# Row maxima of attention from a key difference, and small phases folded together, in a two-layer graph, LSTM and attention kernel

## What was changed

Where both groups of keys of a unit, a and b, lie below the diagonal (192 of the 320 units), TensorE computes q(ka - kb) in place of q ka, ScalarE takes the Relu of it into SBUF, and one VectorE instruction adds the 512 scores q kb and takes the maximum: max(a, b) = b + max(0, a - b). The differences ka - kb are made in the heads phase for three pairs of groups. Norm3 and rms1 become one phase that works out the second variance from the first; the masks are made by GpSimd in that phase; three loads of weights move into the norm phases.

```diff
+def normalise_twice(nc, T):
...
+            s.done(nc.vector.tensor_tensor(tmp[:, :], mv[:, :, 1], inv[0][:, :], ALU.mult))
+            s.done(nc.vector.tensor_tensor(tmp[:, :], tmp[:, :], inv[0][:, :], ALU.mult))
+            nc.vector.tensor_scalar(var[1][:, :], tmp[:, :], 1e-6, None, ALU.add).then_inc(var_ready, 1)
...
+            for t in range(TPG):
+                rows(t)
+            inverse_root(1)
+            dve.wait_ge(loaded, 16)
+            for t in range(NT):
+                if t + TPG < NT:
+                    rows(t + TPG)
+                dve.wait_ge(rows_ready, t + 1)
+                nc.vector.scalar_tensor_tensor(out=T.h1[:, t, :], in0=T.xn[:, t, :], scalar=inv[1][:, t:t + 1],
+                                               in1=T.ln_w[:, :], op0=ALU.mult, op1=ALU.mult).then_inc(scaled_ready, 1)
...
+            nc.gpsimd.memset(T.future_keys[:, :, :], 0.0).then_inc(zeroed, 1)
+            nc.gpsimd.memset(T.past_queries[:, :, :], 0.0).then_inc(zeroed, 1)
...
 def split_heads(nc, T):
...
+                    nc.vector.tensor_tensor(d[:, :], k[(g - 1) % 3][:, :], k[g % 3][:, :], ALU.subtract).then_inc(d_ready, 1)
+                    dve.wait_ge(d_ready, p + 1)
+                    nc.vector.tensor_copy(d_high[:, :], d[:, :]).then_inc(d_high_ready, 1)
+                    dve.wait_ge(d_high_ready, p + 1)
+                    nc.vector.tensor_tensor(d_low[:, :], d[:, :], d_high[:, :], ALU.subtract).then_inc(d_low_ready, 1)
...
 def row_maxima(nc, T):
...
+        doubled = [2 * c + 1 < g for g, k, h, c in units]
...
+                if doubled[u]:
+                    nc.tensor.matmul(sc[u % 3][:, 0, :], T.qs[h][0:K, t * P:(t + 1) * P], T.kd[h // 2][0:K, c * G:(c + 1) * G],
+                                     start=True, stop=True)
+                    nc.tensor.matmul(sc[u % 3][:, 1, :], T.qs[h][0:K, t * P:(t + 1) * P],
+                                     T.ks[h // 2][0:K, (2 * c + 1) * G:(2 * c + 2) * G],
+                                     start=True, stop=True).then_inc(scored, 1)
+                    continue
...
-                nc.vector.reduce_max(part[:, k % 2, h, c:c + 1], sc[u % 3][:, 0:w, :].rearrange("p a s -> p (a s)"),
-                                     AX.X).then_inc(reduced, 1)
+                if doubled[u]:
+                    m = more[(sum(doubled[:u + 1]) - 1) % 3][:, :]
+                    nc.vector.tensor_tensor_reduce(out=m, in0=m, in1=sc[u % 3][:, 1, :], scale=1.0, scalar=LOWEST, op0=ALU.add, op1=ALU.max,
+                                                   accum_out=part[:, k % 2, h, c:c + 1]).then_inc(reduced, 1)
+                else:
+                    nc.vector.reduce_max(part[:, k % 2, h, c:c + 1], sc[u % 3][:, 0:w, :].rearrange("p a s -> p (a s)"),
+                                         AX.X).then_inc(reduced, 1)
...
+                nc.scalar.activation(more[n % 3][:, :], sc[u % 3][:, 0, :], ACT.Relu).then_inc(more_ready, 1)
...
-def make_masks(nc, T):
...
-            load(nc, "neigh", (T.neigh_w[:, :], D["neigh_w"]))
-            normalise(nc, "norm2", T, T.x, T.xn, T.xn_t)
+            normalise(nc, "norm2", T, T.x, T.xn, T.xn_t, load=(T.neigh_w[:, :], D["neigh_w"]))
...
-                load(nc, "ln1", (T.ln_w[:, :], D["ln1"].broadcast_to([P, P])))
-                normalise(nc, "rms1", T, T.xn, T.h1, T.xn_t, rms_weight=T.ln_w, eps=1e-6)
+                normalise_twice(nc, T)
...
-                load(nc, "ln2", (T.ln_w[:, :], D["ln2"].broadcast_to([P, P])))
-                normalise(nc, "rms2", T, T.xn, T.h2, T.xn_t, rms_weight=T.ln_w, eps=1e-6)
+                normalise(nc, "rms2", T, T.xn, T.h2, T.xn_t, rms_weight=T.ln_w, eps=1e-6,
+                          load=(T.ln_w[:, :], D["ln2"].broadcast_to([P, P])))
```

More of the change, by code:

```diff
@@ L118, in _, with normalise @@
                                     base=0, pattern=[[-1, P]], channel_multiplier=1).then_inc(made, 1)
-def normalise(nc, name, T, src, dst, dst_t, rms_weight=None, eps=1e-5, tiles=NT):
+def normalise(nc, name, T, src, dst, dst_t, rms_weight=None, eps=1e-5, tiles=NT, load=None):
     with Phase(nc, name) as ph:
@@ L133, in normalise, with _ @@
         rows_ready, transposed, copied = ph.sem("rows_ready"), ph.sem("transposed"), ph.sem("copied")
+        loaded = ph.sem("loaded")
         block = ph.block()
+        @block.sync
+        def _(sp):
+            if load is not None:
+                sp.dma_start(*load).then_inc(loaded, 16)
+                sp.wait_ge(loaded, 16)
         @block.vector
@@ L159, in _ @@
             s.done(nc.vector.reciprocal(inv[:, :], tmp[:, :]))
+            if rms_weight is not None:
+                dve.wait_ge(loaded, 16)
             for t in range(tiles):
@@ L185, in _ @@
                 nc.scalar.copy(dst_t[:, g * G:(g + 1) * G], tp[g % 2][:, :]).then_inc(copied, 1)
-def load(nc, name, *pairs):
-    with Phase(nc, f"load_{name}") as ph:
-        loaded = ph.sem("loaded")
+def normalise_twice(nc, T):
+    with Phase(nc, "norm3") as ph:
+        stats = ph.sb("stats", [P, NT, 6])
+        mv = ph.sb("mv", [P, NT, 2])
+        var, root, inv = ([ph.sb(f"{n}{i}", [P, NT]) for i in range(2)] for n in ("var", "root", "inv"))
+        tmp = ph.sb("tmp", [P, NT])
+        tp = [ph.ps(f"tp{i}", [P, G]) for i in range(2)]
+        loaded, chain, var_ready, root_ready = (ph.sem(n) for n in ("loaded", "chain", "var_ready", "root_ready"))
+        rows_ready, scaled_ready, transposed, copied = (ph.sem(n) for n in ("rows_ready", "scaled_ready", "transposed", "copied"))
+        zeroed, made = ph.sem("zeroed"), ph.sem("made")
         block = ph.block()
@@ L194, in _, with inverse_root, rows @@
         def _(sp):
-            for dst, src in pairs:
-                sp.dma_start(dst, src).then_inc(loaded, 16)
-            sp.wait_ge(loaded, 16 * len(pairs))
+            sp.dma_start(T.ln_w[:, :], T.D["ln1"].broadcast_to([P, P])).then_inc(loaded, 16)
+            sp.wait_ge(loaded, 16)
+        @block.vector
+        def _(dve):
+            s = Steps(dve, chain)
+            def inverse_root(i):
+                dve.wait_ge(root_ready, i + 1)
+                s.done(nc.vector.reciprocal(inv[i][:, :], root[i][:, :]))
+                s.done(nc.vector.tensor_tensor(tmp[:, :], var[i][:, :], inv[i][:, :], ALU.mult))
+                s.done(nc.vector.tensor_tensor(tmp[:, :], tmp[:, :], root[i][:, :], ALU.add))
+                s.done(nc.vector.tensor_scalar(tmp[:, :], tmp[:, :], 0.5, None, ALU.mult))
+                s.done(nc.vector.reciprocal(inv[i][:, :], tmp[:, :]))
+            for t in range(NT):
+                s.mark(nc.vector.bn_stats(stats[:, t, :], T.x[:, t, :]))
+            s.sync()
+            for t in range(NT):
+                s.mark(nc.vector.bn_aggr(mv[:, t, :], stats[:, t, :]))
+            s.sync()
+            nc.vector.tensor_scalar(var[0][:, :], mv[:, :, 1], 1e-5, None, ALU.add).then_inc(var_ready, 1)
+            dve.wait_ge(var_ready, 1)
+            inverse_root(0)
+            s.done(nc.vector.tensor_tensor(tmp[:, :], mv[:, :, 1], inv[0][:, :], ALU.mult))
+            s.done(nc.vector.tensor_tensor(tmp[:, :], tmp[:, :], inv[0][:, :], ALU.mult))
+            nc.vector.tensor_scalar(var[1][:, :], tmp[:, :], 1e-6, None, ALU.add).then_inc(var_ready, 1)
+            dve.wait_ge(var_ready, 2)
+            def rows(t):
+                nc.vector.tensor_scalar(T.xn[:, t, :], T.x[:, t, :], mv[:, t, 0:1], inv[0][:, t:t + 1],
+                                        ALU.subtract, ALU.mult).then_inc(rows_ready, 1)
+            for t in range(TPG):
+                rows(t)
+            inverse_root(1)
+            dve.wait_ge(loaded, 16)
+            for t in range(NT):
+                if t + TPG < NT:
[3 more added lines that the diff above has]
+                                               in1=T.ln_w[:, :], op0=ALU.mult, op1=ALU.mult).then_inc(scaled_ready, 1)
@@ new lines, in _ @@
+        @block.tensor
+        def _(pe):
+            for g in range(NG):
+                pe.wait_ge(scaled_ready, TPG * (g + 1))
+                if g >= 2:
+                    pe.wait_ge(copied, g - 1)
+                for k in range(TPG):
+                    last = nc.tensor.transpose(tp[g % 2][:, k * P:(k + 1) * P], T.h1[:, TPG * g + k, :], T.ident[:, :])
+                last.then_inc(transposed, 1)
+        @block.scalar
+        def _(act):
+            for i in range(2):
+                act.wait_ge(var_ready, i + 1)
+                nc.scalar.activation(root[i][:, :], var[i][:, :], ACT.Sqrt).then_inc(root_ready, 1)
+            for g in range(NG):
+                act.wait_ge(transposed, g + 1)
+                nc.scalar.copy(T.xn_t[:, g * G:(g + 1) * G], tp[g % 2][:, :]).then_inc(copied, 1)
@@ new lines, in _ @@
+        @block.gpsimd
+        def _(pool):
+            nc.gpsimd.memset(T.ident16[:, :], 0.0).then_inc(zeroed, 1)
+            nc.gpsimd.memset(T.future_keys[:, :, :], 0.0).then_inc(zeroed, 1)
```

(79 more changed lines are left out.)

## The computation

```python
def _rmsnorm(v, w):
    return v * jax.lax.rsqrt(jnp.mean(v * v, axis=-1, keepdims=True) + EPS_RMS) * w
...
h = _rmsnorm(x, ln1_w)          # x here is the layernorm of the residual stream
q = (h @ wq.T).reshape(Bx, Tx, NH, HD).transpose(0, 2, 1, 3)
k = (h @ wk.T).reshape(Bx, Tx, NKV, HD).transpose(0, 2, 1, 3)
...
q = q * cos + _rotate_half(q) * sin
k = k * cos + _rotate_half(k) * sin
...
scores = jnp.einsum('bhtd,bhsd->bhts', q, k) / jnp.sqrt(jnp.float32(HD))
scores = jnp.where(causal[None, None], scores, jnp.float32(-1e+30))
att = jax.nn.softmax(scores, axis=-1)
y = jnp.einsum('bhts,bhsd->bhtd', att, v).transpose(0, 2, 1, 3).reshape(Bx, Tx, Cx)
```

## Baseline

| what | value |
|---|---|
| median time | 7527.15 us |
| profiled execution, its own time | 7527.26 us |
| its span in the trace | 7525.4 us |
| busy: PE, DVE, ACT, POOL | 60%, 74%, 38%, 3% |
| LSTM phase | to about 5646 us |
| norm3, ln1 load, rms1 | 5999.7 to 6042.9 us |
| heads | 6042.9 to 6116.4 us |
| masks | 6116.4 to 6123.2 us |
| maxima | 6123.2 to 6484 us |
| maximum of 128 x 1024 scores on DVE, mean | 1215 ns |
| accumulator read on DVE, as in the LSTM, mean | 141 ns |

### Profiler output for the unedited kernel

The page is one execution under the profiler, slowest core; times in us unless marked ns, Lnnn a source line. Parts: engine busy times, 40 slices in busy tenths (PEclk is TensorE's granted clock), DMA queues, the critical chain, the costliest instruction groups (busy, mean ns, idle before and its releaser), DMA issues. The chain is left out here.

```text
span 7525.4 us, 179183 instructions
## 1 busy us (share of the span) xinstructions
PE 4512.9 (60%) x57632; PEld 3044.0 (40%) x57632; DVE 5588.1 (74%) x30725; ACT 2830.9 (38%) x14714; POOL 217.7 (3%) x504
## 2 busy tenths in 40 slices
PE   4555555555555555555555555555447869899799
PEld 3444444444444444444444444444333421344344
DVE  7777777777777777777777777777656679999544
ACT  3333333333333333333333333333320010488333
POOL 0000000000000000000000000000000020000111
PEclk6555555555555555555555555555558975799899
DMA  1000000000000000000000000000004610000000
GB/s 46 14 13 14 14 13 14 14 13 14 14 14 13 14 14 13 14 14 13 14 14 14 13 14 14 13 14 13 2 2 157 202 50 0 2 1 1 25 4 6
DMA packets 93263, 164.30 MB, mean 22 GB/s; under 512 B 8711, under 2 KB 23087, under 8 KB 92337
## 3 DMA queue, kind: packets, MB, share of 16 engines
q1 hardware_dynamic: 89009, 150.47, 6.4%
q10 hardware_dynamic: 2816, 2.10, 0.1%
q0 software_dynamic: 512, 0.53, 0.0%
HBM read 146.25 MB, written 2.10 MB: 20 GB/s over the span
## 5 line engine op out<-in xcount | busy, mean ns | idle before, releaser
L431 PE MATMUL lstm_gates<-lstm_h_parts,lstm_wrec 128*128 128x1 f16 x36864 | 1786.0, 170 | 2623.1 <-DVE lstm_h_parts L582 2623.0
L431 PEld LDWEIGHTS lstm_gates<-lstm_h_parts,lstm_wrec 128*128 128x128 f16 x36864 | 1451.4, 107 | 3222.6 <-DVE lstm_h_parts L582 3222.4
L487 ACT ACTIVATE lstm_tanhs<-lstm_gates 128x3 f32<-128x3 f32 x4096 | 707.4, 173 | 2458.3 <-PE lstm_gates L431 2458.3
L582 DVE TENSOR_TENSOR_SCAN lstm_h_parts<-lstm_tanh_pair,lstm_one_less 128x2 f16<-128x2 f32 x4096 | 677.1, 165 | 909.3 <-ACT lstm_tanh_pair L495 909.3
L599 DVE RECIPROCAL lstm_rec<-lstm_dist 128x52 f32<-128x52 f32 (+1 forms) x2560 | 1168.1, 460 | 0.2
L495 ACT ACTIVATE lstm_tanh_pair<-lstm_c_sum 128x1 f32<-128x1 f32 x4096 | 639.0, 156 | 938.2 <-DVE lstm_terms L577 938.2
L577 DVE SCALAR_TENSOR_TENSOR lstm_terms<-lstm_tanhs 128x2 f32<-128x2 f32 x4096 | 658.2, 161 | 358.2 <-ACT lstm_tanhs L487 234.9
L431 PE MATMUL lstm_gate_o<-lstm_h_parts,lstm_wrec 128*128 128x1 f16 x12288 | 894.2, 165 | 0.0
L587 DVE TENSOR_SCALAR hid_t<-lstm_tanh_pair 128x1 f32<-128x1 f32 x4096 | 868.6, 212 | 0.0
L454 PE MATMUL lstm_acc<-msg,lstm_wt 128*128 128x128 f32 x2048 | 780.2, 488 | 38.2 <-DVE lstm_wt L607 35.2
L585 DVE TENSOR_TENSOR_SCAN lstm_h_parts<-lstm_tanh_pair,lstm_h_parts 128x2 f16<-128x2 f32 x4096 | 664.5, 162 | 139.4 <-DVE lstm_h_parts L582 0.2
(11 more groups left out here) (264 smaller groups left out, 4745.2 us busy)
## 6 DMA issues: line engine op xcount, KB each, us to landing
lstm_ring<-in_adj SPq DMA_DIRECT2D x256, 256.0 KB, 2.7
gnn_ring<-in_adj SPq DMA_DIRECT2D x64, 1024.0 KB, 5.2
w<-in_w SPq DMA_DIRECT2D x2, 1364.0 KB, 9.4
heads_cos<-in_cos SPq DMA_DIRECT2D x8, 256.0 KB, 3.2
heads_sin<-in_sin SPq DMA_DIRECT2D x8, 256.0 KB, 3.6
qs<-heads_q_high SPq DMA_DIRECT2D x64, 32.0 KB, 2.2
out<-x SPq DMA_DIRECT2D x8, 256.0 KB, 2.3
ks<-heads_k_high ACTq DMA_DIRECT2D x16, 64.0 KB, 2.4
```

What stands on the lines that cost most here:

```text
L431: return nc.tensor.matmul(o, wrec[:, w, g, :], h_parts[:, (n - 1) % NH, 2 * k + 2:2 * k + 3], start=False, stop=True, skip_group_check=True)
L487: nc.scalar.activation(tanhs[:, 0:3], gates[t % 2][:, i, :], ACT.Tanh, scale=unscale).then_inc(tanhs_ready, 1)
L582: nc.vector.tensor_tensor_scan(out=h[:, 0:3:2], data0=tanh_pair[:, :], data1=one_less[:, :], initial=1.0, op0=ALU.mult, op1=ALU.subtract). ...
```

## On the chip

New time over old: 0.987, so faster.

The kernel after takes 7429.89 us (median of 4 runs, 7424.82 to 7430.56) against 7527.19 us before (median of 4 runs, 7524.53 to 7534.66): a ratio of 0.987, 95% interval 0.9858 to 0.9882, or 97 us less. The profiled execution has a span of 7428.4 us.

What follows compares the result with a forecast made beforehand. VectorE was taken to bound the maxima, with TensorE the limit if its clock stayed low. Gains of 50 + 13 + 7 + 4 - 6 = 68 us, rounded down to 65, gave 7462 us, between 7425 and 7515.

Steps and rivals of the forecast that it cites:

- VectorE bounds the phase: Phase of the maxima: VectorE sets the pace, busy 226.74 of the last 229 us.
- The price of the new instruction: Maxima: priced like the two-input operation, 752 ns, lengthened slightly by the accumulator read, to 0.78 us for 512 columns.
- TensorE's clock would rise only partly: Maxima: granted clock of 0.54 rises partly (0.73 before 6250 us), gain taken as 50 us; only some 30 if it stayed.
- the 67 us freed: Maxima: 192 replaced instructions, each 0.35 us cheaper, free 67 us of VectorE.
- fits beside them: Maxima: the Relu of 512 columns on the idle ScalarE fits beside the matmuls, whose number stays; no cost was given.
- The 17 us held back for the clock: Maxima: of 67 us freed on VectorE only 50 counted, as TensorE's clock was expected to rise only partly.
- Outside the maxima: Other phases: norms save about 13 us, masks 7, two loads 2 each; key differences add about 6.
- The merged norms: Stretch of the two norms: loses its second statistics and the barrier with the load, about 13 of 43 us.
- the key differences: Heads: they add about 6 us of VectorE.
- The 3 us set aside for GpSimd beside the norm: Norm phase: the sum of 68 us was rounded down to 65 for GpSimd's mask work beside the norm.
- The way to the other side: Maxima: new instruction at a scan's pace costs 1.35 us; 42 us lost against 18 gained, 7551 us; chance of slower 0.11.
- the maxima term: Phase of the maxima: a gain of 50 us, taken from 67 us of VectorE freed.

## Looking back

### Why the prediction was right, and which term was too small

The main cause of the 97 us is the phase of the row maxima, 364.7 us before and 283.1 after. VectorE sets its pace, and in 192 of 320 units a maximum over 1024 scores, one every 1.13 us, became an add with a running maximum over 512, one every 0.61 us. With the new maxima and heads alone the kernel was 73.1 us faster, with the folded small phases alone 22.6 us.

- **That VectorE bounds the phase: right.** It was busy 349 of 356 us before. With the matmuls of the pair units issued twice in the kernel before, TensorE's clock late in the phase rose from 0.54 to 1.00 and the time did not move (ratio 0.9998).
- **The price of the new instruction, put at 0.78 us: too high, and the largest error.** The prediction priced it from a two-input instruction of 752 ns, lengthened slightly for the accumulator read. It takes 684 ns, and its neighbour starts 0.61 us after it; the read of 83 ns runs inside that time. 192 x (0.78 - 0.61) = 33 us were missed. The old instruction had been taken from its duration of 1215 ns down to 1.13 us in the stream; for the new one that step was left out.
- **That TensorE's clock would rise only partly, for which the 67 us freed were cut to 50: the clock rose further,** to 0.91 over the phase and 0.97 late. With one of two matmuls left out of the kernel after, it fell to 0.53 late in the phase, and the phase took 292.2 us, only 9.1 more. The high clock is not what gained the time; with two matmuls a unit it keeps TensorE out of the way. Where it dropped for a moment, the new instructions stood 0.85 us apart instead of 0.61.
- **That the Relu "fits beside them": not free.** ScalarE was idle enough, but the Relu's 0.6 us stands between the matmul and the release of one of three score buffers. VectorE's idle time in the phase rose from 7.4 to 19.9 us, and with the Relu left out the phase took 263.5 us, 19.6 less (a single run). Not all of this is the Relu's latency: of the 11.1 us in which VectorE is seen to wait for it, 7.3 lie in or just behind moments at the low clock, and 2.8 behind copies that ScalarE makes in the same queue.
- **The 17 us held back for the clock: about the right amount, by luck.** 100 us were freed and 82 gained, so 18 were lost, but to waits that the prediction did not name as well as to moments at the low clock. So the missed price, 33 us, is nearly the whole error of this term, 82 us for 50.
- **Outside the maxima: right as a sum.** The merged norms gave 12 us (13 forecast), the masks 6 (7), two loads 2.1 and 3.3 (4 together); the key differences cost 8.1 us, by the heads of a kernel without them, where 6 were forecast, with 5.5 us of VectorE in their nine instructions and the rest in waits. Net 15, as forecast, by errors of 1 to 2 us that cancel. The 3 us set aside for GpSimd beside the norm did not show: the 32 rows of statistics took 6.28 us with the mask work beside them, as before (6.29).
- **The way to the other side, a custom instruction at the pace of a scan (1284 ns for 512 columns): it did not happen,** 684 ns.

The forecast of 7462 us was 32 us too high, which is the maxima term. The measured 7430 us lies within the stated 7425 to 7515, but only 5 us above its lower end.

### What to carry to other kernels

Price an instruction in a dense stream by the distance between starts on both sides of a change, not by its duration plus everything that trails it. When work moves to an idle engine, add its latency to the round trip of the buffers as well as its busy time to that engine, and look at what else stands in that engine's queue: ScalarE was busy 46% of the phase, and the phase was still 19.6 us shorter without the Relu. A low TensorE clock beside a saturated VectorE can be a sign of waiting and not a limit (0.54 or 1.00, the same time), but ask what the clock will be once VectorE is faster.

### What the runs showed of the hardware that was not expected

An f32 add that also yields the maximum, with one operand in PSUM, takes 684 ns for 512 columns, while an add with a running state as a scan takes 1284 ns. Its accumulator read (83 ns) starts together with the next instruction and adds nothing; the accumulator reads of the LSTM have 141 ns. The mean granted clock in four dense streams paced by VectorE: two matmuls of 512 columns in 1.13 us had 0.54, four had 1.00, two in 0.61 us had 0.97, and one in about 0.61 us had 0.53. The stream at 0.54 and the one at 1.00 took the same time.
